# Setup with split loads, and 64-wide attentions that normalise their own input and output

### What does this kernel compute?

```python
x = x + tanh(g_xattn[0]) * L0_xattn(layernorm(x), ctx_768)
x = x + tanh(g_ffn[0])   * L0_ffn(layernorm(x))
...
x = x + tanh(g_xattn[2]) * L2_xattn(layernorm(x), ctx_768)
x = x + tanh(g_ffn[2])   * L2_ffn(layernorm(x))
...
def L0_xattn(x, context, Wq, Wk, Wv, Wo, bo):   # L2_xattn is the same; 8 heads of 64, 120 keys of 96
    q, k, v = x @ Wq, context @ Wk, context @ Wv
    attn = softmax(q @ k.T * 64 ** -0.5)
    return (attn @ v) @ Wo + bo
```

### What was edited?

The loads are split: x in four pieces and the context in two on the SyncE queue; the constants' inputs, gates and the first attention's weights on the ScalarE queue; all other weights (`later_loads`) are loaded in the first attention's block. The context transposes and the state space constants share one block, `setup`. `attention64` computes statistics, scales and transposes each group of its input ahead of its queries, and does the same with its updated x behind the residual, with the router product. The `norm_stage` calls on both sides of the two `attention64` calls go, and `later_weights` moves behind the routing. The diff, cut to its core:

```diff
-        with nc.Block() as block:
-            @block.sync
-            def _(sp):
...
-                load(sp, ctx_in, t["ctx_768"].rearrange("b k c -> k b c"), ld)
-                load(sp, x[:, :, :], t["x"].rearrange("b s d -> s b d"), ld)
-                load(sp, gates[:, 0:4], row("g_xattn", 4, P), ld)
-                load(sp, gates[:, 4:8], row("g_ffn", 4, P), ld)
-                load(sp, router2_in[:], t["L2_ffn_router_w"], ld)
-                load(sp, textmask_in[:], t["mask_BxS_bf1"], ld)
-                load(sp, columns[:, 0:1], column("L3_xattn_D_skip"), ld)
-                load(sp, columns[:, 1:2], column("L3_xattn_log_dt"), ld)
-                for k, name in enumerate(("A_re", "A_im", "C_re", "C_im")):
-                    load(sp, s4_in[:, k, :], t[f"L3_xattn_{name}"], ld)
-                attention_weights(0, ld)
-
-                for n in (1, 2):
-                    attention_weights(n, later)
...
-                sp.wait_ge(*ld(loads[ld]))
-            ffn0 = sig("ffn0")
-
-            @block.scalar
-            def _(act):
-                act.wait_ge(*ld(loads[ld]))
-                act.activation(gates[:, :], gates[:, :], ACT.Tanh)
-
-                act.dma_start(l0_gate.rearrange("p (e f) -> p e f", e=E), t["L0_ffn_w_gate"].rearrange("e d f -> d e f")).then_inc(ffn0.sem, 16)
-                act.dma_start(l0_up.rearrange("p (e f) -> p e f", e=E), t["L0_ffn_w_up"].rearrange("e d f -> d e f")).then_inc(ffn0.sem, 16)
...
+        def later_loads(sp):
+
+            sp.dma_start(l0_gate.rearrange("p (e f) -> p e f", e=E), t["L0_ffn_w_gate"].rearrange("e d f -> d e f")).then_inc(ffn0.sem, 16)
+            sp.dma_start(l0_up.rearrange("p (e f) -> p e f", e=E), t["L0_ffn_w_up"].rearrange("e d f -> d e f")).then_inc(ffn0.sem, 16)
+            sp.dma_start(l0_down, t["L0_ffn_w_down"].rearrange("e f d -> (e f) d").rearrange("(c p) d -> p c d", p=P)).then_inc(ffn0.sem, 16)
+            for n in (1, 2):
+                attention_weights(sp, n, later)
+            load(sp, columns[:, 0:1], column("L3_xattn_D_skip"))
+            load(sp, bq1[:], column("L1_xattn_bq"))
...
+            x_src, ctx_src = t["x"].rearrange("b s d -> s b d"), t["ctx_768"].rearrange("b k c -> k b c")
             with nc.Block() as block:
+                @block.sync
+                def _(sp):
+                    sp.dma_start(x[:, 0:8, :], x_src[:, 0:8, :]).then_inc(x_in_ok[0].sem, 16)
+                    for h in range(2):
+                        sp.dma_start(ctx_in[:, 16 * h:16 * h + 16, :], ctx_src[:, 16 * h:16 * h + 16, :]).then_inc(ctx_in_ok[h].sem, 16)
+                    for h in range(1, 4):
+                        sp.dma_start(x[:, 8 * h:8 * h + 8, :], x_src[:, 8 * h:8 * h + 8, :]).then_inc(x_in_ok[h].sem, 16)
+
+                @block.gpsimd
+                def _(pool):
+                    pool.memset(ones[:], 1.0).then_inc(const.sem, 1)
...
                 @block.scalar
                 def _(act):
+                    load(act, dt, column("L3_xattn_log_dt"), s4_ok)
+                    for k, name in enumerate(("A_re", "A_im", "C_re", "C_im")):
+                        load(act, s4_in[:, k, :], t[f"L3_xattn_{name}"], s4_ok)
+                    load(act, gates[:, 0:4], row("g_xattn", 4, P), gates_in)
+                    load(act, gates[:, 4:8], row("g_ffn", 4, P), gates_in)
+                    load(act, router2_in[:], t["L2_ffn_router_w"], small_in)
+                    load(act, textmask_in[:], t["mask_BxS_bf1"], small_in)
+                    attention_weights(act, 0, ld)
+                    act.wait_ge(*s4_ok(loads[s4_ok]))
                     act.activation(dt, dt, ACT.Exp).then_inc(acted.sem, 1)
                     act.wait_ge(*acted(1))
                     act.activation(decay, a_re, ACT.Exp, scale=dt).then_inc(acted.sem, 1)
+                    act.wait_ge(*gates_in(loads[gates_in]))
+                    act.activation(gates[:, :], gates[:, :], ACT.Tanh).then_inc(acted.sem, 1)
                     act.wait_ge(*made(9))
                     act.activation(sine, angle, ACT.Sin)
                     act.activation(cosine, quarter, ACT.Sin).then_inc(acted.sem, 1)
+                    for g in range(0, NG, 2):
+                        act.wait_ge(*ctx_in_t(g + 1))
+                        act.copy(ctxT[:, g * GK:(g + 1) * GK], banks[g][0:CD, 0:GK])
+                    act.copy(router[2][:], banks[0][:, GK:GK + E])
+
+                @block.tensor
+                def _(pe):
+                    pe.wait_ge(*const(2))
+                    pe.wait_ge(*small_in(32))
+                    pe.transpose(banks[0][:, GK:GK + E], router2_in[:], ident[0:E, 0:E])
+                    pe.wait_ge(*masks_ok(1))
+                    pe.transpose(banks[1][:, GK:GK + B], textmask_f[:], ident[0:B, 0:B])
+                    for b in range(B):
+                        if b % 16 == 0:
+                            pe.wait_ge(*ctx_in_ok[b // 16](16))
+                        ins = pe.transpose(banks[b // 4][0:CD, (b % 4) * KEYS:(b % 4 + 1) * KEYS], ctx_in[:, b, :], ident[0:KEYS, 0:KEYS])
+                        if b % 4 == 3:
+                            ins.then_inc(ctx_in_t.sem, 1)
 
                 @block.vector
                 def _(dve):
+                    dve.wait_ge(*s4_ok(80))
...
+                    dve.wait_ge(*small_in(32))
+                    dve.tensor_copy(textmask_f[:], textmask_in[:]).then_inc(masks_ok.sem, 1)
+                    dve.wait_ge(*const(2))
+                    dve.tensor_reduce(quad[:], ident[:].rearrange("p (q r i) -> p r q i", q=4, r=4), AX.XY, ALU.add)
+                    dve.wait_ge(*acted(4))
...
+                    for g in range(1, NG, 2):
+                        dve.wait_ge(*ctx_in_t(g + 1))
+                        dve.tensor_copy(ctxT[:, g * GK:(g + 1) * GK], banks[g][0:CD, 0:GK])
+                        if g == 1:
+                            dve.tensor_copy(tokmask[:], banks[1][:, GK:GK + B])
+                    dve.wait_ge(*ld(80))
+                    gated_weights(dve, 0)
+            acted.close(4)
+            const.close(2)
+            ctx_in_t.close(NG)
+            for name in STARTED:
+                sig(name).close(1)
+
+        setup()
...
-        def attention64(n, prefetch=None):
+        def attention64(n, prefetch=None, route=None, width=E, double=False, gamma=None, beta=None):
...
+            LAST = B + 6
+
+            def head_group(m, c):
+                g = (m + 1) // G + 2
+                return [g] if (m + 1) % G == c and g < NG else []
+
+            def tail_group(m, k):
+                g, rest = divmod(m - 4 - k, G)
+                return [g] if rest == 0 and 0 <= g < NG else []
+
+            units = [("t", 0, 0), ("t", 1, 0)] + [(kind, 0, c) for c in range(4) for kind in "qk"]
+            for m in range(-1, LAST):
+                g, c = divmod(m + 1, G)
                 if g + 1 < NG:
                     units += [("q", g + 1, c), ("k", g + 1, c)]
-                units.append(("v", m // G, m % G))
+                if g < NG:
+                    units.append(("v", g, c))
+                units += [("t", h, 0) for h in head_group(m, 3)]
+                units += [("n", h, 0) for h in tail_group(m, 4)]
             place = {unit: r for r, unit in enumerate(units)}
-            copied = {"q": q_ok, "k": k_ok, "v": v_ok}
-            made = {"q": q_made, "k": k_made, "v": v_made}
+            copied = {"q": q_ok, "k": k_ok, "v": v_ok, "t": xnT_ok, "n": out_ok}
+            each = {"q": 4, "k": 4, "v": 4, "t": 1, "n": 1}
+            made = {"q": q_made, "k": k_made, "v": v_made, "t": turned, "n": out_turned}
...
+                        elif kind == "t":
+                            pe.wait_ge(*xn_ok(g + 1))
+                            for j in range(G):
+                                ins = pe.transpose(unit_bank[r % 2][:, j * P:(j + 1) * P], xn[:, j, :], ident[:])
+                        elif kind == "n":
+                            pe.wait_ge(*xn_out_ok(g + 1))
+                            for j in range(G):
+                                ins = pe.transpose(unit_bank[r % 2][:, j * P:(j + 1) * P], xn_out[:, j, :], ident[:])
...
+                    def router_product(g):
+                        if n == 0 and g == 0:
+                            pe.wait_ge(*later(loads[later]))
+                        pe.wait_ge(*out_ok(g + 1))
+                        after(pe, lg_ok, g)
+                        after(pe, x_ok, min(g * G + 2 * G, B))
+                        for j in range(G):
+                            ins = pe.matmul(lg_bank[:, j * width:(j + 1) * width], xnT[:, g * GT + j * P:g * GT + (j + 1) * P], route[:],
+                                            start=True, stop=True)
+                        ins.then_inc(lg_made.sem, 1)
+
+                    unit("t", 0, 0)
+                    unit("t", 1, 0)
                     for c in range(4):
                         unit("q", 0, c)
                         unit("k", 0, c)
```

(194 more changed lines are left out.)

56 lines of the change are left out of this document (7 added, 49 removed).

### What does the profiler show before the change?

One profiled execution on the slowest core, in us unless ns is written; L12 is line 12 of the kernel. 1 busy time (PEld: TensorE's weight loads), 2 busy tenths in 40 slices (PEclk: granted clock), 3 DMA queues, 4 the chain that ended last, 5 costly groups with the idle time before them and its releaser, 6 DMA issues. The chain is left out here.

```text
span 2891.6 us, 44286 instructions
## 1 busy us (share of the span) xinstructions
PE 2441.4 (84%) x13859; PEld 1573.6 (54%) x13859; DVE 1644.8 (57%) x4329; ACT 1082.9 (37%) x2150; POOL 1081.6 (37%) x1464
## 2 busy tenths in 40 slices
PE   0799699999999968885979994999999999658865
PEld 0477556666666636564435774665555655336323
DVE  1667533333333357776246665467887877732665
ACT  0355222222222226552224551566556655310221
POOL 0233378880000026663342332355455555410331
PEclk9899799999999969996989996999999999655785
DMA  7000000000000020000220000000000000022001
GB/s 184 1 1 1 1 1 1 0 0 2 0 0 0 0 69 26 2 2 1 74 44 1 1 1 0 1 1 1 1 1 1 1 1 1 1 59 58 0 0 29
DMA packets 48880, 41.09 MB, mean 14 GB/s; under 512 B 11681, under 2 KB 38060, under 8 KB 48716
## 3 DMA queue, kind: packets, MB, share of 16 engines
q1 hardware_dynamic: 45555, 32.69, 4.5%
q10 hardware_dynamic: 3120, 6.29, 0.7%
q0 software_dynamic: 48, 0.13, 0.0%
HBM read 36.74 MB, written 2.36 MB: 14 GB/s over the span
## 5 line engine op out<-in xcount | busy, mean ns | idle before, releaser
L1238 DVE TENSOR_TENSOR big_b<-big_b,psum 128x512 f32<-128x512 f32 x256 | 176.0, 688 | 428.5 <-PE psum L1193 372.7
L1213 ACT ACTIVATE big_b<-psum 128x512 f32<-128x512 f32 x256 | 152.8, 597 | 514.1 <-PE psum L1191 514.1
L1182 PEld LDWEIGHTS psum<-big_a,big_b 128*128 128x128 f32 x2048 | 268.6, 192 | 121.5 <-issue 121.5
L1191 PE MATMUL psum<-xnT,big_a 128*128 (+1 forms) x512 | 264.0, 597 | 9.0 <-PEq L1044 9.0
L1182 PE MATMUL psum<-big_a,big_b 128*128 128x128 f32 x2048 | 269.6, 275 | 0.0
L470 POOL TENSOR_TENSOR all_rstd<-all_spread,minus_half 128x4 f32 x56 | 56.3, 1039 | 553.3 <-DVE all_spread L434 553.2
L1193 PE MATMUL psum<-xnT,big_a 128*128 (+1 forms) x512 | 262.4, 594 | 0.0
L1640 PEld LDWEIGHTS psum<-big_b,big_a 128*128 128x128 f32 x1600 | 209.4, 196 | 67.0 <-issue 62.6
L1910 POOL TENSOR_TENSOR big_a<-big_a 128x512 f32<-128x512 f32 x100 | 128.6, 1286 | 307.3 <-DVE big_a L1890 237.1
L738 POOL TENSOR_TENSOR big_b<-big_b 128x960 f32<-128x960 f32 x64 | 114.6, 1791 | 308.2 <-DVE big_b L712 308.2
L1640 PE MATMUL psum<-big_b,big_a 128*128 128x128 f32 x1600 | 219.8, 282 | 0.0
(11 more groups left out here) (354 smaller groups left out, 5017.2 us busy)
## 6 DMA issues: line engine op xcount, KB each, us to landing
big_b<-expert_weights SPq DMA_DIRECT2D x64, 128.0 KB, 3.1
big_a<-kernel_pad SPq DMA_DIRECT2D x8, 1024.0 KB, 10.0
big_a<-in_L_ffn_w_gate_dram ACTq DMA_DIRECT2D x1, 2048.0 KB, 11.8
big_a<-in_L_ffn_w_up_dram ACTq DMA_DIRECT2D x1, 2048.0 KB, 17.2
out_dram<-x SPq DMA_DIRECT2D x8, 256.0 KB, 2.3
big_a<-in_L_ffn_down_w_dram SPq DMA_DIRECT2D x1, 1536.0 KB, 8.0
big_b<-in_ctx_dram SPq DMA_DIRECT2D x1, 1440.0 KB
wq<-in_L_xattn_Wq_dram SPq DMA_DIRECT2D x2, 256.0 KB, 4.2
```

The costliest lines, as they stand in the source:

```text
L1182: ins = pe.matmul(sum_bank[order.index(e) % SUMS][:, j * P:(j + 1) * P], hidden[c % HIDDEN][r, j * P:(j + 1) * P], parts[c][2][r, :], star ...
L1191: pe.matmul(gate_bank[c % 2][:, :], gate, tokens, start=True, stop=True).then_inc(g_made.sem, 1)
L1213: act.activation(acted[c % 2], gate_bank[c % 2][:, :], ACT.Silu).then_inc(silu_ok.sem, 1)
L1238: dve.tensor_tensor(hidden[c % HIDDEN], acted[c % 2], up_bank[c % 2][:, :], ALU.mult).then_inc(h_ok.sem, 1)
```

### How long did it take before?

| | before |
|---|---|
| time, median of 3 runs | 2891.46 us (2888.68 to 2898.08) |
| profiled execution, its own time | 2893.3 us |
| span of its trace | 2891.6 us |
| PE busy | 2441.4 us (84%) |
| VectorE (DVE) busy | 1644.8 us (57%) |
| ScalarE (ACT) busy | 1082.9 us (37%) |
| GpSimd (POOL) busy | 1081.6 us (37%) |
| mean granted TensorE clock | 0.887 |

### What was expected?

TensorE was taken to set the pace inside both attentions and mostly wait around them. Attention 0: -43 - 18 - 27 + 17 = -71; attention 2: -18 + 2 - 27 + 17 = -26; together -97, giving 2,792 us, range 2,774 to 2,815.

### Did it help?

New time over old: 0.9755, so faster.

The changed kernel takes 2823.86 us, median of 4 runs (2818.94 to 2825.48), against 2894.39 us before (median of 4 runs): a ratio of 0.9755, 95% interval 0.9733 to 0.9777. It is 70.5 us faster. The prediction was 2,792 us, 97 us less by its sum, with a range that ended at 2,815; so the gain is real and 27 us smaller than forecast. The profiled execution took 2818.94 us, and its span is 2817.2 us, 74.4 us under that of before.

The account below looks back on a forecast made before the run.

Parts of the forecast that it names:

- The setup was to end 43 us earlier: At the kernel's start, small VectorE steps run beside loads and context transposes; setup ends near 26 us, 43 us earlier.
- The normalisation ahead of attention 0: First normalisation, 69.28 to about 97 us, shrinks to two groups' latency, an estimated 9 us: another 18 us off.
- 16 forecast: At attention 2's entry, about 18 us go, less 2 us for cold products.
- 27 us were to go behind each attention: Behind attentions 0 and 2, only the last group's normalisation and logits stay exposed, about 9 us; 27 us go each time.
- TensorE's additional work: Inside each attention, transposes and router passes cost TensorE 0.5 + 0.5 + 0.86 us per group, 15 us per attention.
- VectorE was to stay just under TensorE: Inside the attentions, VectorE's 4.6 us per item gains 1.75, TensorE's 6.7 grows to 7.2; 2 us of stalls allowed per attention.
- The slower way that it named: VectorE sets the attentions' period, an item rising over 3 us to 9.7 and more, giving about 2,900 us; chance slower 0.01.
- the 131 us forecast to go around the attentions: Forecast savings in the four stretches before and behind attentions 0 and 2: 61, 27, 16 and 27 us.

### Why was the prediction right in its direction and wrong in its size?

The kernel got 70.5 us faster, and not 97, because VectorE's new normalising jobs were put right behind the residual, where GpSimd scales the probabilities, and are held up by it. With those jobs moved to the other side of the sum of the exponentials, and nothing else changed, the kernel took 2778.8 us and not 2823.86: the hold costs 45 us. What made the kernel faster at all is that loads issued late no longer hold up the start (42.9 us with the new setup alone) and that the normalisations on both sides of the attentions run inside them (another 25.7 us, and 70.8 without the hold).

- **The setup was to end 43 us earlier.** Right. With the setup alone the kernel took 42.9 us less. In the changed kernel the statistics begin at 23.1 us, 46.2 us earlier. The chain of small steps, the loads and the context transposes overlap, and the late weights, now loaded during the attention, lengthen it by under 1 us (221.6 against 220.9).
- **The normalisation ahead of attention 0 was to shrink to an estimated 9 us.** Right: 8.5 us from the first statistics to the first query product. Ahead of attention 2, 10.2 us are left of 29.1; that is 18.9 us saved, with 16 forecast.
- **27 us were to go behind each attention.** Nearly: 26.3 and 24.8 us. What stays exposed behind attention 0 is 10.4 us and not 9: statistics, steps, power, scaling, transposes and logits of one group, with TensorE's router product at half clock (1.89 us for eight passes, 0.96 us inside the attention).
- **TensorE's additional work was to be 1.86 us per group, 15 us per attention.** Right for a group: with the jobs moved, four items take 28.17 us against 26.40, which is 1.77 us more. Too high for an attention, where TensorE's busy time up to the last residual grew by 11.0 us in that kernel: two groups of the input are transposed ahead of the first query, and the last group's output behind the last residual.
- **VectorE was to stay just under TensorE, with 2 us of stalls per attention.** This is the step that failed. It summed VectorE's jobs (4.6 + 1.75 us for an item, against the 7.2 us that TensorE needs for one) with the durations of the separate normalisation stage. There GpSimd has small powers of 128x4 numbers under way, about 1.0 us each, beside which eight scalings took 2.27 us, and 2.23 once the powers were done. In the new place GpSimd has a 128x960 instruction under way, and four scalings take 2.79 us, not 1.11, and a 128x4 step takes 1.76, not 0.16. The holds are 5.8 us per group. They bring VectorE from 5.8 us of work for an item (with the jobs moved) to 7.2, which is 91% busy; the key copies and exponentials come late, and four items take 31.5 us. The attentions, which were to grow by 17 us each (15 of work, 2 of stalls), grew by 35.9 and 31.5 us. With the jobs moved they grew by 10.6 and 10.2: without the hold there are no additional stalls, and even the 17 were too many.
- **The slower way that it named was VectorE's summed work setting the period.** It saw the right engine for the wrong reason: the sum never reached the period, and the same jobs in another place cost TensorE nothing. Its price was off as well. An item was to have to rise by over 3 us, to 9.7 us; but the 131 us forecast to go around the attentions are used up by 2.05 us on each of 64 items, at about 8.7 us. Measured were 7.9 us.

Part of the nearness of the total is luck: beside the 33.4 us by which the attentions grew too much, 5.0 us more than forecast went around them, and 5.8 us elsewhere, which nothing in the change explains.

A sign of the hold stood in the trace of before. In the normalisation behind attention 0, where two 128x512 copies on GpSimd (1.17 us) fall beside them, eight scalings took 2.70 us (342.07 us) and not 2.25 (337.04 us).

The Trainium skill describes such a hold in SBUF — State Buffer, section "Who interferes with whom": VectorE and GpSimd share one pair of SBUF ports, a VectorE instruction with two SBUF inputs contends for it with a GpSimd instruction that reads SBUF, one in a two-port mode contends with GpSimd too, the pair is held for a whole instruction, and "Issue order, not op shape, decides who blocks." This trace agrees: a `tensor_tensor` of two SBUF inputs that starts 0.08 us after GpSimd ends with it, 1.76 us later, and one that starts no later than GpSimd takes its 0.16 us. The scalings read one SBUF tensor and were held too (2.79 us); which mode they ran in no view shows. The page also says that an instruction with one SBUF input outside those modes does not contend, and that on trn2 `tensor_reduce` never does. The trace agrees there too: statistics, at 0.86 to 0.87 us, and the reduction from PSUM, at 1.15 us, keep their length.

Not all is settled. In the changed kernel TensorE's clock fell to half near the end of both attentions (the last part of this document), and with the jobs moved it did not. This is a small part of the 45 us: from the kernel with the jobs moved to the changed one attention 0 is longer by 25.2 us and TensorE's busy time in it by 7.0, attention 2 by 21.3 and 4.6. A lower clock shows as longer products, so by this estimate it accounts for 11.6 us of 46.5 at most; the other 35 are waits. The 5.8 us outside the attentions stay open; 4.3 of them lie behind attention 2, in a stretch that took 1084.6 us here, 1088.9 before and 1094.5 with the jobs moved, with TensorE's busy time at 911.5, 916.4 and 922.6.

### What carries over to other kernels?

When work moves into a pipeline, its durations from the old place are good only if the same engines are busy beside it: look at what GpSimd has under way at the moment where VectorE's instruction will start, and at whether that instruction reads two operands from SBUF or scales SBUF to SBUF. Put instructions that read PSUM (the residual, the maximum) or statistics beside GpSimd, and the others behind it; here the same instructions in another order were worth 45 us. A hold shows as busy time, so an engine that grows in busy time without growing in work is the sign of it.

### What did the runs show of the hardware?

A tiny instruction can take as long as another engine's large one: VectorE's 128x4 subtraction and additions, 0.16 us alone, took up to 1.77 us beside GpSimd. The source view of that line in the changed kernel gives count, then shortest, median and longest in ns:

```profile
L424 DVE TENSOR_TENSOR all_moments<-all_stats x43: 152/206/1766, 24.1 to 2747.8; 128x4 f32<-128x4 f32 x40, 128x32 f32<-128x32 f32 x3
```

In the middle of both attentions the 1.76 us come twice in every group. With the jobs moved, the same line reads:

```profile
L424 DVE TENSOR_TENSOR all_moments<-all_stats x43: 150/158/206, 24.1 to 2709.4; 128x4 f32<-128x4 f32 x40, 128x32 f32<-128x32 f32 x3
```

There no step of that chain took over 0.35 us inside the attentions. Single ones in the normalisations elsewhere still did (up to 1.14 us).

TensorE's granted clock fell to half inside an attention, after waits of 0.8 and 1.2 us in a stretch where queries and keys are no longer made. Two transposes of eight passes in the changed kernel, both behind such a wait:

```profile
260.59 1.09 PE L650 MATMUL psum<-ident,big_b 128*120 128x128 f32 x8 [1.24 <-POOL big_b L881]
...
268.19 1.92 PE L650 MATMUL psum<-ident,big_b 128*120 128x128 f32 x8 [1.24 <-POOL big_b L881]
```

The granted clock was 1.00 from 260 to 268 us (2.4 GHz) and 0.52 from 268.19 to 270.10, next to the 0.5 of 1.2 GHz. One such wait did not bring it down: the first of the two rows is still at full length, and so is the same transpose behind a wait of 1.24 us with the jobs moved (257.56 us). Before the change, with waits of up to 1.0 us, the same stretch of attention 0 had no such fall either.
